# A four-layer graph network on eight cores: the second key block's ReLU edges of layer 0 kept in PSUM, with a new order of steps

**Profiler page.** How to read it: one execution, slowest core, us unless ns; L and a number is a source line. 1 busy time by engine, 2 the same in 40 slices (tenths; PEclk the granted TensorE clock), 3 DMA queues, 4 the chain that set the end, 5 groups by cost and what they waited for, 6 DMA issues and landing times.

```text
span 128.3 us, 2629 instructions; the slowest of 8 cores (126.8 to 128.3 us)
## 1 busy us (share of the span) xinstructions
PE 118.0 (92%) x798; PEld 91.0 (71%) x798; DVE 107.0 (83%) x365; ACT 87.1 (68%) x207; POOL 47.5 (37%) x88
## 2 busy tenths in 40 slices
PE   6996999999999999999999999999999899989900
PEld 2584748886699669987899779869586655656900
DVE  6612469999898999999998969656989998999981
ACT  4000599999999799978434375473779998998400
POOL 2000320700489602860275465204271144262240
PEclk9999999999999999999999999999999999999975
DMA  4889992000000000000000000000000000001012
GB/s 121 212 241 256 270 323 79 0 0 0 3 5 0 0 0 5 3 0 0 0 3 5 0 0 0 5 0 0 3 3 0 5 0 0 0 0 41 5 41 82
DMA packets 4573, 5.48 MB, mean 43 GB/s; under 512 B 336, under 2 KB 3920, under 8 KB 4560
## 3 DMA queue, kind: packets, MB, share of 16 engines
q1 hardware_dynamic: 4560, 5.32, 14.7%
HBM read 4.79 MB, written 0.52 MB: 41 GB/s over the span
## 4 chain that ended last, share of the span: by engine, by line
PE 70%; DVE 11%; DMA 7%; ACT 3%; issue 3%; SPq 2%; POOLq 1%; DVEq 0%; POOL 0%; ACTq 0%
PE bank L586 22%; PE bank L573 11%; DVE Wt L1015 7%; DMA fpw_sb<-fpw 7%; PE bank L598 6%; PE bank L632 5%; PE bank L650 4%; PE bank L555 3%; PE bank L623 3%; PE bank L607 3%; PE bank L640 2%; PE bank L678 2%; PE bank L533 2%; PE bank L497 2%; PE bank L633 1%
## 5 line engine op out<-in xcount | busy, mean ns | idle before, releaser
L788 ACT ACTIVATE Wt<-bank,minus_E,E 128x256 f32<-128x256 f32 x80 | 38.8, 627 | 0.5 <-PE bank L555 0.3
L1015 DVE SCALAR_TENSOR_TENSOR Wt<-Wt,E,limit 128x256 f32<-128x256 f32 x80 | 35.8, 509 | 0.0
L586 PEld LDWEIGHTS bank<-G,Wt 128*128 128x128 f32 x256 | 29.7, 192 | 1.3 <-issue 1.1
L586 PE MATMUL bank<-G,Wt 128*128 128x129 f32 x256 | 30.4, 275 | 0.0
L573 PE MATMUL bank<-Wp,xT 128*128 128x512 f32 x32 | 15.8, 596 | 0.0
L1037 DVE SCALAR_TENSOR_TENSOR zsum<-bank,rden,zsum 128x128 f32<-128x128 f32 x56 | 15.5, 343 | 0.3
L743 ACT COPY G<-bank 128x512 f32<-128x512 f32 x16 | 9.6, 646 | 1.8 <-PE bank L573 1.8
L1209 POOL TENSOR_TENSOR row_R<-row_R 64x256 f32<-64x256 f32 x4 | 2.4, 606 | 19.0 <-ACT row_R L759 19.0
L555 PE MATMUL bank<-row_R,select 96*128 96x256 bf16 (+1 forms) x48 | 8.6, 277 | 0.1
L632 PE MATMUL bank<-late_sb,agg2T 128*128 128x512 f32 x16 | 8.2, 593 | 0.0
L731 ACT COPY Wp<-bank 128x512 f32<-128x512 f32 x2 | 1.2, 585 | 10.0 <-PE bank L497 9.9
(11 more groups left out here) (151 smaller groups left out, 236.3 us busy)
## 6 DMA issues: line engine op xcount, KB each, us to landing
adjT<-adjT SPq DMA_DIRECT2D x4, 256.0 KB, 9.7
late_sb<-late SPq DMA_DIRECT2D x1, 833.0 KB, 11.4
rows_sb<-row_pack SPq DMA_DIRECT2D x1, 704.0 KB, 10.9
xT<-xT SPq DMA_DIRECT2D x4, 128.0 KB, 5.1
fpw_sb<-fpw SPq DMA_DIRECT2D x1, 512.0 KB, 8.5
x_in<-x SPq DMA_DIRECT2D x4, 128.0 KB, 10.1
out<-x SPq DMA_DIRECT2D x4, 128.0 KB, 1.8
fold_sb<-fold SPq DMA_DIRECT2D x1, 320.0 KB, 3.4
```

Of the source, the lines that this page charges most:

```text
L586: mm = pe.matmul(out_bank[:, k:k + GV], Wt[p][:, m, h, n * P:(n + 1) * P], G[p][:, m, h, :], start=m == 0, stop=m == NB - 1)
L788: nc.scalar.activation(spread_row if in_bank(s, m) else weight_buffer[s][p][:, m, h, :], spread_row, ACT.Relu, scale=E[s][p][:, m, column: ...
L1015: nc.vector.scalar_tensor_tensor(out=w, in0=edges, scalar=E2[s][p][:, m, column:column + 1], in1=limit[g][:, m, :], op0=ALU.add, op1=ALU.m ...
```

**Old kernel.**

| | value |
|---|---|
| time, median of 3 runs | 130.21 us (130.19 to 130.26) |
| the profiled execution's own time | 130.28 us |
| its span on the slowest core | 128.3 us (cores 126.8 to 128.3) |
| TensorE matmul busy | 118.0 us, 92% |
| VectorE busy | 107.0 us, 83% |
| ScalarE busy | 87.1 us, 68% |
| GpSimd busy | 47.5 us, 37% |
| the chain that ended last | PE 70%, DVE 11%, DMA 7%, ACT 3% |

**Task.**

```python
feat_proj = (feats @ fc_w + fc_b).reshape(bs, n, HEADS, dim).transpose(0, 2, 1, 3)
q = feat_proj @ q_w + q_b
k = feat_proj @ k_w + k_b
logits = q + jnp.swapaxes(k, -1, -2)
masked = logits + (1.0 - adj_mat[:, None]) * NEG
masked = jax.nn.leaky_relu(masked, negative_slope=0.01)
attn = jax.nn.softmax(masked, axis=-1)
out = attn @ feat_proj
out = out.transpose(0, 2, 1, 3).reshape(bs, n, HEADS * dim)
out = out @ fp_w + fp_b + feats
return jax.nn.sigmoid(out)
...
x = _layernorm(x + _L0_gnn_ref(x, adj, ...), axis=-1)
x = _layernorm(x + _L1_gnn_ref(x, adj, ...), axis=-1)
x = _layernorm(x + _L2_gnn_ref(x, adj, ...), axis=-1)
x = _layernorm(x + _L3_gnn_ref(x, adj, ...), axis=-1)
```

**Modification.**

`EDGES_IN_BANK` gets layer 0 beside layer 3. By the functions shown above this does four things in layer 0: the edges and weights of a pair go key block by key block instead of head by head; the two edge tiles of block 1 are written into the spread's bank; VectorE's first tile of block 1 waits for all four edges of the pair; and the bank comes free when the pair's weights are done, not when its edges are. No tile or operation is added or dropped. All four compute lists are reordered as well, from `0:fold_bias` on for TensorE.

```diff
@@ -31,7 +31,7 @@
 FLOOR = 2.0 ** -80
 GV = P + 1
 NBLOCKS = 2
-EDGES_IN_BANK = (3,)
+EDGES_IN_BANK = (0, 3)
 DIRECT = (3,)
 GROUPS = ((0, 3), (3, 6), (6, 8))
 UNITS = [(g, nb) for g in range(3) for nb in range(NBLOCKS)]
@@ -56,49 +56,49 @@
         0:store 1:store 2:store 3:store""",
     tensor="""
         0:fold_qk 0:fold_qk3 0:rows0 0:fold_values/0 0:offsets0 0:fold_values/1 0:values/1 0:turn_K0 0:values/0
-        0:spread0/1 0:spread0/0 0:values/3 0:values/2 0:spread0/2 0:fold_bias 1:values/1 0:attend/1 0:attend/0
-        1:values/3 0:spread0/3 1:spread0/0 0:attend/2 0:attend/3 1:values/0 1:spread0/3 0:attend/5 0:attend/4
-        1:spread0/1 2:values/1 2:values/0 1:values/2 1:spread0/2 2:values/2 2:spread0/3 1:attend/1 1:attend/0
-        2:spread0/0 2:spread0/1 1:attend/5 1:attend/2 1:attend/3 1:attend/4 0:aggregate1 3:values/1 3:values/0
-        0:hidden1 2:values/3 2:spread0/2 3:values/3 0:project1 3:spread0/3 2:attend/0 3:spread0/1 3:spread0/0
-        2:attend/1 2:attend/2 2:attend/3 0:aggregate2 3:values/2 1:aggregate1 3:spread0/2 2:attend/4 1:hidden1
-        0:hidden2/0 2:attend/5 0:hidden2/1 3:attend/0 1:project1 3:attend/3 3:attend/1 3:attend/4 3:attend/5
-        3:attend/2 1:aggregate2 2:aggregate1 1:hidden2/1 2:hidden1 1:hidden2/0 0:turn_silu/0 2:project1 0:turn_silu/1
-        0:project2 3:aggregate1 2:aggregate2 1:turn_silu/1 3:hidden1 1:turn_silu/0 2:hidden2/0 3:project1 0:turn_x3
-        2:hidden2/1 1:project2 3:aggregate2 0:rows3 0:values3 3:hidden2/1 3:hidden2/0 0:offsets3 1:turn_x3
-        2:turn_silu/0 0:turn_K3 1:rows3 2:turn_silu/1 2:project2 1:offsets3 0:spread3/1 3:turn_silu/0 3:turn_silu/1
-        1:values3 0:spread3/0 1:turn_K3 3:project2 2:turn_x3 1:spread3/1 2:rows3 0:attend3 3:turn_x3 2:offsets3
-        1:spread3/0 3:rows3 0:turn_out3 2:turn_K3 3:offsets3 2:spread3/1 2:spread3/0 1:attend3 3:turn_K3 2:values3
-        3:spread3/0 1:turn_out3 2:attend3 3:spread3/1 3:values3 2:turn_out3 3:attend3""",
+        0:fold_bias 0:spread0/0 0:spread0/1 0:values/2 0:spread0/2 0:values/3 1:values/0 1:values/1 0:spread0/3
+        0:attend/1 0:attend/0 0:attend/3 1:values/2 1:spread0/1 0:attend/2 2:values/1 1:spread0/2 1:values/3
+        2:values/0 1:spread0/0 0:attend/4 2:values/2 2:spread0/1 0:attend/5 2:values/3 1:spread0/3 2:spread0/3
+        1:attend/0 1:attend/1 3:values/0 1:attend/2 1:attend/3 1:attend/4 0:aggregate1 1:attend/5 2:spread0/0
+        0:hidden1 3:values/3 3:values/1 3:values/2 2:spread0/2 0:project1 2:attend/1 2:attend/0 3:spread0/1 2:attend/3
+        1:aggregate1 3:spread0/0 2:attend/2 2:attend/5 1:hidden1 3:spread0/2 2:attend/4 0:aggregate2 1:project1
+        3:spread0/3 3:attend/1 3:attend/0 0:hidden2/1 0:hidden2/0 3:attend/2 3:attend/3 2:aggregate1 3:attend/5
+        3:attend/4 1:aggregate2 2:hidden1 1:hidden2/1 1:hidden2/0 0:turn_silu/0 2:project1 0:turn_silu/1 0:project2
+        3:aggregate1 2:aggregate2 3:hidden1 1:turn_silu/1 2:hidden2/0 3:project1 1:turn_silu/0 2:hidden2/1 1:project2
+        0:turn_x3 3:aggregate2 0:rows3 0:values3 3:hidden2/1 3:hidden2/0 0:offsets3 1:turn_x3 2:turn_silu/0
+        2:turn_silu/1 1:rows3 0:turn_K3 2:project2 0:spread3/0 1:offsets3 3:turn_silu/0 3:turn_silu/1 1:turn_K3
+        0:spread3/1 3:project2 2:turn_x3 1:spread3/0 2:rows3 1:spread3/1 2:offsets3 0:attend3 2:turn_K3 1:values3
+        3:turn_x3 0:turn_out3 2:spread3/0 3:rows3 2:values3 3:offsets3 2:spread3/1 1:attend3 3:spread3/0 3:turn_K3
+        1:turn_out3 2:attend3 3:spread3/1 3:values3 2:turn_out3 3:attend3""",
     scalar="""
-        0:value_weights/0 0:exponentials0 0:value_weights/1 0:values/1 0:factors0 0:values/0 0:edges0/0 0:edges0/1
-        0:edges0/2 0:values/3 0:values/2 1:values/1 0:edges0/3 1:values/3 1:edges0/0 1:edges0/3 1:values/0 1:edges0/1
-        2:values/1 0:tanh0 1:values/2 2:values/0 1:edges0/2 2:edges0/3 2:values/2 0:norm/T 2:edges0/0 2:edges0/1
-        0:sum1 3:values/1 3:values/0 1:tanh0 0:relu1 2:edges0/2 3:values/3 2:values/3 3:edges0/3 3:edges0/0 3:edges0/1
-        1:norm/T 3:values/2 1:sum1 0:sum2 3:edges0/2 0:squares/0 1:relu1 0:squares/1 2:tanh0 0:tanh2/1 2:norm/T
-        0:tanh2/0 1:sum2 2:sum1 1:squares/1 3:tanh0 2:relu1 1:squares/0 0:silu_T/0 0:silu_T/1 1:tanh2/1 1:tanh2/0
-        3:sum1 2:sum2 3:relu1 2:squares/0 1:silu_T/1 0:x3_T 1:silu_T/0 2:squares/1 3:sum2 2:tanh2/0 2:tanh2/1
-        3:squares/1 0:values3 3:squares/0 1:x3_T 0:exponentials3 2:silu_T/0 2:silu_T/1 3:tanh2/0 3:tanh2/1 0:factors3
-        0:edges3/1 3:silu_T/0 1:factors3 3:silu_T/1 1:exponentials3 0:edges3/0 2:x3_T 1:values3 1:edges3/1 3:norm/D
-        3:x3_T 0:out3_T 2:exponentials3 1:edges3/0 2:factors3 2:edges3/1 3:exponentials3 2:edges3/0 1:out3_T 2:values3
+        0:value_weights/0 0:exponentials0 0:value_weights/1 0:factors0 0:values/1 0:values/0 0:edges0/0 0:edges0/1
+        0:edges0/2 0:values/2 0:values/3 1:values/0 1:values/1 0:edges0/3 1:values/2 1:edges0/1 2:values/1 1:edges0/2
+        1:values/3 1:edges0/0 2:values/0 2:edges0/1 2:values/2 0:tanh0 1:edges0/3 2:edges0/3 2:values/3 0:norm/T
+        3:values/0 0:sum1 2:edges0/0 1:tanh0 0:relu1 3:values/3 2:edges0/2 3:values/2 1:norm/T 3:values/1 3:edges0/1
+        1:sum1 3:edges0/0 1:relu1 3:edges0/2 2:tanh0 0:sum2 3:edges0/3 2:norm/T 0:squares/0 0:squares/1 2:sum1 1:sum2
+        0:tanh2/1 0:tanh2/0 3:tanh0 2:relu1 1:squares/1 1:squares/0 0:silu_T/0 0:silu_T/1 1:tanh2/1 3:sum1 1:tanh2/0
+        2:sum2 3:relu1 1:silu_T/1 2:squares/0 1:silu_T/0 2:squares/1 0:x3_T 3:sum2 2:tanh2/0 0:values3 2:tanh2/1
+        3:squares/1 3:squares/0 1:x3_T 2:silu_T/0 0:exponentials3 2:silu_T/1 0:factors3 3:tanh2/1 3:tanh2/0 0:edges3/0
+        3:silu_T/0 3:silu_T/1 1:exponentials3 0:edges3/1 2:x3_T 1:factors3 1:edges3/0 1:edges3/1 2:exponentials3
+        0:out3_T 3:norm/D 1:values3 3:x3_T 2:factors3 2:edges3/0 2:values3 3:exponentials3 2:edges3/1 1:out3_T
         3:factors3 3:edges3/0 2:out3_T 3:values3 3:edges3/1""",
     vector="""
-        0:qk_weights 0:bias_terms/0 0:kmax0 0:bias_terms/1 0:qk3_weights 0:logits0 1:limits 0:bias_terms/2
-        0:bias_terms/3 0:weights0/0 0:weights0/1 0:bias0 0:weights0/2 0:head_sum/0 0:weights0/3 0:head_sum/1
-        1:weights0/0 0:head_sum/2 1:weights0/1 0:moments/T 1:weights0/3 1:weights0/2 1:head_sum/0 1:head_sum/1
-        1:head_sum/2 2:weights0/1 2:weights0/0 2:weights0/2 0:residual1 1:residual0 0:moments/C 2:weights0/3
-        1:moments/T 0:norm/C 2:head_sum/0 2:head_sum/1 3:weights0/1 3:weights0/0 3:weights0/3 3:weights0/2
-        2:head_sum/2 1:residual1 0:gate/0 0:gate/1 2:moments/T 1:moments/C 3:head_sum/0 1:norm/C 3:head_sum/1
-        3:head_sum/2 0:silu/0 0:silu/1 3:moments/T 2:residual1 2:moments/C 1:gate/1 3:norm/T 1:gate/0 2:norm/C
-        1:silu/1 0:residual2 1:silu/0 0:moments/D 0:norm/D 3:residual1 3:moments/C 3:norm/C 1:residual2 2:gate/0
-        1:moments/D 2:gate/1 0:kmax3 2:silu/0 1:norm/D 0:logits3 2:silu/1 1:kmax3 3:gate/0 3:gate/1 3:silu/0
-        2:residual2 3:silu/1 1:logits3 2:moments/D 0:weights3/1 2:norm/D 1:split3 3:residual2 3:moments/D 0:weights3/0
-        2:kmax3 1:weights3/1 2:logits3 3:kmax3 0:normalise3 1:weights3/0 3:logits3 2:weights3/1 0:moments/F
-        2:weights3/0 0:norm/F 1:normalise3 3:weights3/0 1:moments/F 2:normalise3 3:weights3/1 2:residual3 1:norm/F
-        2:moments/F 3:normalise3 3:residual3 3:moments/F 2:norm/F 3:norm/F""",
+        0:qk_weights 0:bias_terms/0 0:qk3_weights 0:kmax0 0:bias_terms/1 0:logits0 0:bias_terms/2 0:bias_terms/3
+        0:weights0/0 0:bias0 0:weights0/1 1:limits 0:weights0/2 0:head_sum/0 0:weights0/3 0:head_sum/1 1:weights0/1
+        1:weights0/2 1:weights0/0 0:head_sum/2 2:weights0/1 0:moments/T 1:weights0/3 2:weights0/3 1:head_sum/0
+        1:head_sum/1 1:head_sum/2 2:weights0/0 1:residual0 1:moments/T 0:residual1 0:moments/C 2:weights0/2
+        2:head_sum/0 0:norm/C 3:weights0/1 2:head_sum/1 3:weights0/0 2:head_sum/2 3:weights0/2 1:residual1 1:moments/C
+        2:moments/T 3:weights0/3 1:norm/C 3:head_sum/0 3:head_sum/1 0:gate/1 0:gate/0 3:head_sum/2 0:silu/1 0:silu/0
+        3:moments/T 2:residual1 2:moments/C 3:norm/T 1:gate/1 2:norm/C 1:gate/0 1:silu/1 0:residual2 0:moments/D
+        1:silu/0 0:norm/D 3:residual1 3:moments/C 3:norm/C 1:residual2 2:gate/0 1:moments/D 0:kmax3 2:gate/1 1:norm/D
+        2:silu/0 2:silu/1 0:logits3 1:kmax3 3:gate/1 3:gate/0 3:silu/1 3:silu/0 2:residual2 1:logits3 2:moments/D
+        0:weights3/0 2:norm/D 1:split3 3:residual2 3:moments/D 2:kmax3 0:weights3/1 2:logits3 1:weights3/0
+        1:weights3/1 0:normalise3 3:kmax3 3:logits3 2:weights3/0 2:weights3/1 0:moments/F 1:normalise3 3:weights3/0
+        0:norm/F 1:moments/F 2:normalise3 3:weights3/1 2:residual3 1:norm/F 2:moments/F 3:normalise3 3:residual3
+        3:moments/F 2:norm/F 3:norm/F""",
     gpsimd="""
-        0:split0 0:limits 0:x_terms 1:x_terms 0:residual0 2:limits 0:rsqrt/T 0:own_terms 2:x_terms 0:bias_parts
```

(3 more changed lines are left out.)

**Forecast.** The prediction took TensorE to bound layers 0 to 2 and a chain through layer 3's weights, with VectorE mostly busy, to bound the end: 130.21 - 0 - 0 + 0.1 = 130.3 us, range 129.4 to 131.3.

**Effect.** About level: a run takes 0.31% less time than it did.

The kernel takes 129.70 us (median of 20 runs, 130.26 us for the kernel before beside it), a ratio of 0.9969 with a 95% interval of 0.9956 to 0.9982: 0.3% faster. Ratios here compare fast executions alone, since in some executions the cores of one die show a lower granted clock and the time is some per cent longer. The profiled execution shows a slowest core of 128.3 us in both kernels, so the slowest cores' spans hide the difference. What sets a core's span apart from its neighbours' is when `fpw` arrives, a weight matrix that a DMA loads: the first product with it (L497 on TensorE) starts between 10.6 and 12.5 us, by core and run. From that product's start to the end of VectorE's last norm, seven of the eight cores agree to 0.02 us within the changed kernel and all eight to 0.1 us within the kernel before.

What follows compares the result with a forecast made beforehand.

Steps and rivals of the forecast that it cites:

- end part: The stretch from 96 us on, where VectorE is busy 28.37 of 32 us and the chain runs through layer 3's weights.
- the reordering of the lists behind 96 us: New list order from 96 us on: a few tenths of a microsecond either way, entered as 0.
- the closing of VectorE's 3.6 us without work there: After 96 us, the strongest way to a faster kernel: closing a fifth of VectorE's idle time would give 129.5 us.
- ScalarE was to be relieved of 2.9 us: Layer 0's 32 edge tiles, 91 ns less each in the bank: 2.9 us of slack, worth 0 in time.
- VectorE was to be relieved of 1.1 us: Layer 0's 32 weight tiles, 34 ns less each from the bank: 1.1 us of slack, worth 0 in time.
- The bank's worth of 0 in layer 0: Layer 0: shorter edge and weight tiles only buy slack, since the end does not wait for them; 0 us.
- TensorE sets the pace there: Layers 0 to 2: the chain of waits stays on TensorE, busy for all 8.00 us from 24 to 32 us.
- The coupling's 0.1 us: Layer 0: block-1 weights wait for four edges and the bank is held until weights are done; costs 0.1 us.

**Why the direction was missed.**

**The main cause.** The prediction expected 130.3 us, no gain; measured were 129.70 us against 130.26 us. The 0.3% came from the new order of the end part, layer 3 above all, and not from layer 0's edges. With only the end part's lists changed the kernel took 129.42 us, a ratio of 0.9961 (0.9932 to 0.999), and 113.00 us from TensorE's first product with `fpw`, a weight matrix that a DMA loads, to VectorE's last norm, against 113.78 us before; with everything changed but the end part it took 130.29 us, a ratio of 1.0013 (0.9986 to 1.004), and 113.89 us. The two differences, -0.78 and +0.11 us, add up to the -0.67 us that the whole change shows within 0.02 us (113.13 us, -0.65).

The +0.11 us hides two large terms. Step by step, the kernel before takes 113.78 us; the end part's new lists make it 113.00 us; the new lists everywhere, with layer 0's edges still in SBUF, make it 114.72 us, 1.72 us more; the bank then takes 1.59 us back, to 113.13 us. Their sum, +0.13 us, agrees with the +0.11 us within 0.02 us. So the new order of the front part is a loss that the bank all but repays.

**The end part was priced as noise: the step that failed.** The prediction took the reordering of the lists behind 96 us for a few tenths either way and put 0 in the sum; it measured -0.78 us. It named the closing of VectorE's 3.6 us without work there as the way to 129.5 us. That is close to the time measured, but by luck, as the idle time did not shrink. On core 1, from layer 3's first product to the last norm, before and then with the end part's lists alone (stretch, its length, then busy us of PE, PEld, DVE, ACT, POOL, clock, DMA share, GB/s):

```profile
87.48:124.52 37.04, 31.71 (x218) 22.40 (x216) 34.62 (x102) 27.98 (x73) 14.09 (x26) 0.94 0.04 11
```

```profile
88.80:125.08 36.28, 29.91 (x218) 21.53 (x216) 33.77 (x102) 27.91 (x73) 13.67 (x26) 0.97 0.04 11
```

VectorE's idle time went from 2.42 to 2.51 us, and its busy time from 34.62 to 33.77 us, 0.85 us less for the same 102 instructions. Most of that is in two weight tiles: they took 1.28 and 0.95 us before, the two long ones after 0.84 and 0.73 us, and a normal one takes 0.48 us. That is 1.27 us of standing still in the busy column before, 0.61 us after, 0.66 us less; the other 0.2 us were not traced to a place. TensorE's granted clock does not explain the gain: it was 1.00 from 88 to 120 us in both.

**Those tiles alone are not the cause.** With GpSimd's last residual of graphs 0 and 1 cut to 8 of 128 columns in the old order, the standing still fell to 0.18 us and the length behind `fpw`, on the five cores that didn't lose clock before 120 us, by only 0.01 to 0.20 us. VectorE was then idle instead: from layer 3's first product on, its busy time on core 4 fell from 34.62 to 33.95 us and its idle time rose from 2.42 to 2.93 us. On core 0 it stood for ScalarE 0.19 us ahead of one tile and 0.18 us ahead of another. In the old order ScalarE had a gap of its own, of 0.8 us, where it stood for TensorE's turn of graph 3's x3; in the kernel before (core 0), and the same list of waits after:

```profile
ACT x3T L743 <- PE bank L658: 0.8, 1, 0.8
ACT V L743 <- PE bank L665: 0.2, 1, 0.2
```

```profile
ACT V L743 <- PE bank L665: 0.4, 2, 0.2
ACT out3T L743 <- PE bank L678: 0.3, 1, 0.3
```

The new order gives ScalarE graph 1's second pair of edges there. It took that gap and half of VectorE's standing away at once. That both were needed fits these numbers but was only argued, not isolated: moving that one pair alone gave a ratio of 1.0225, since it also moved every bank behind it, and the new TensorE and VectorE lists with ScalarE's old one gave 1.1624. Which moves in the end part make up the 0.78 us stays open.

**ScalarE was to be relieved of 2.9 us: it was relieved of nothing.** The prediction took the means of the page's groups, 627 ns into SBUF and 536 ns into the bank, for costs of a tile. On core 1, twelve edges took 5.41 us into SBUF and 5.41 us when half of them went into the bank, 0.45 us a tile. The tiles of that row last 0.56 to 0.63 us each but start 0.45 us apart, so a duration holds overlap with its neighbours, and the two groups came from different stages. In one duration there is a small difference, a minimum of 521 ns into the bank and 547 ns into SBUF in the kernel before. The Trainium skill, "ScalarE: Activation LUTs", section "Step-by-step: what each stage is for", says that an ACTIVATE into PSUM is faster than one into SBUF and calls PSUM the lower-latency port: this trace agrees by 26 ns in the duration of one, and shows none of it in the pace of a row of them.

**VectorE was to be relieved of 1.1 us: by the wrong reason.** 509 against 475 ns was again a difference of means; the medians are 478 and 476 ns, and VectorE's busy time is 107.0 us before and 107.2 us after. What the bank saves depends on the order: with the new lists, it takes VectorE's busy time between the first product with `fpw` and layer 3's first product from 70.60 to 67.98 us. A weight tile has two tile inputs, the edges and the limit. With both in SBUF, it can stand while GpSimd works: in the new order without the bank, a tile of 0.95 us began at 24.44 us, 0.22 us into a GpSimd addition of 0.89 us. With the edges in PSUM no tile exceeded 0.486 us, beside GpSimd or not, on any core of any run. The Trainium skill, "SBUF — State Buffer", section "Who interferes with whom", says that a VectorE instruction with two SBUF inputs contends with a GpSimd instruction that reads SBUF and one with at most one SBUF input does not. The trace agrees for GpSimd's larger instructions, with 0.95 against 0.48 us; a tile that started beside its instructions on 128x2 elements, which read SBUF as well, kept its 0.48 us. GpSimd pays as well: of its additions over 128x256 on core 1 of the kernel before, eight that no weight tile overlaps took 0.72 to 0.73 us, and six of the eight that overlap such weight tiles took 0.87 to 0.97 us.

**The bank's worth of 0 in layer 0 was right only for order and bank together.** Up to the first product of layer 3 the way behind `fpw` was 76.74 us before and 76.87 us after. The prediction's reason, that TensorE sets the pace there, fits the old order: five long tiles happened before 90 us, 1.39 us together, and TensorE shows no wait of 0.2 us or more for a weight tile there. In the new order the bank is worth 1.59 us: with that order and the edges in SBUF the kernel took 131.19 us, a ratio of 1.0074, ten long tiles added up to 3.88 us and VectorE became the engine that the chain follows. With the same kernel and GpSimd's self terms and first residual's terms cut to 8 of 128 columns it took 129.22 us, a ratio of 0.9917, with no edge of layer 0 in the bank. So the new order is one that asks more of VectorE, and the bank pays for it, by sparing VectorE the standing beside GpSimd.

**The coupling's 0.1 us was met by luck.** The prediction put 0.1 us on banks that are held until the weights are done. The front part as a whole costs 0.11 to 0.13 us, but that is 1.72 us for the order less 1.59 us for the bank, and neither term was in the sum; what the coupling alone costs in these lists was not measured. In lists not made for it, it is dear: with layer 0's edges in the bank, the old lists and a single step of VectorE moved, the kernel took 155.75 us, a ratio of 1.1951, about 25 us more. TensorE stood 11.4 us ahead of value products for a bank that weights held, and its granted clock was 0.79 and 0.64 in two stretches where it stood.

**What to carry to other kernels.**

Before a group's mean becomes the cost of a tile, look at its minimum, median and maximum: equal medians with a long maximum suggest that the instruction stands for something, and the busy column then holds waiting time. Where VectorE combines two SBUF tiles beside a busy GpSimd, an input that stays in PSUM costs nothing in pace and removes that standing, at the price of a bank held longer, which has to be planned into TensorE's list. And when a change is "this, in a new order", price the order as a change of its own, stretch by stretch, above all in the end part, where VectorE was busy 34.62 of 37.04 us and a tile that stands is paid in full unless another engine is late as well. A small total can be two large terms that cancel: run the order alone and each part of the lists alone before saying that a piece is worth nothing.

**What the runs showed of the hardware that I had not expected.**

- Contention between VectorE and GpSimd is visible tile by tile: 0.48 us clear of GpSimd, 0.61 to 0.95 us when one of GpSimd's larger instructions came first, 1.28 us behind two in a row; never over 0.486 us when one input is in PSUM. Behind GpSimd's instructions on 128x2 elements, up to 0.7 us long, a tile kept its 0.48 us.
- An edge tile in PSUM or SBUF has the same pace on ScalarE, 0.45 us.
- The same lists can lose clock on one core and keep it on another: with one pair moved in the end part, TensorE was busy 2.54 of 4 us on core 1 and 2.53 on core 4 from 104 to 108 us; from 108 to 112 us core 1's granted clock was 0.69 and core 4's 1.00 (2.4 GHz), for lengths behind `fpw` of 116.66 and 115.11 us.
- The arrival of `fpw` scatters by up to 1.9 us between cores and runs (10.6 to 12.5 us), more than twice what the change is worth; the length behind it repeats to 0.09 us over the eight cores of the kernel before and to 0.02 us over seven of the changed one.
